# Summing weighted attention channels on TensorE instead of VectorE

### What is the reference?

```python
def wl_step(acc, wl):
    cpm, iw = wl
    m = cpm[None, :, None, None]
    scores = jnp.einsum('bhqd,bhkd->bhqk', Q * m, K * m) * SCALE
    scores = scores * jnp.cos(KERR * scores * scores)
    attn = jax.nn.softmax(scores, axis=-1)
    out = jnp.einsum('bhqk,bhkd->bhqd', attn, V)
    return (acc + out * iw, None)
acc, _ = jax.lax.scan(wl_step, acc0, (cos_pm, interference_weights))
combined = acc / WL_CHANNELS
```

### What does the change do?

TensorE adds the weighted channels. VectorE's weight writes its result to a new tile, shares, and no longer adds it up; eight products with the identity accumulate the channels of a half body in PSUM bank 7, and VectorE transposes that bank. The value products thus have three banks in place of four. Bodies 1 and 2 have six units on VectorE in place of five. The last fold is done in three parts, and the warm-up products ahead of the output are split.

```diff
-WARM_COLD, WARM_LOADED, WARM_OUTPUT, WARM_NORM = 12, 2, 17, 26
+WARM_COLD, WARM_LOADED, WARM_FOLD, WARM_OUTPUT, WARM_NORM = 12, 2, 4, 9, 26
...
+SHARES_AT = 5
...
-OFFLOADED = ((6, 14, 18, 26, 30),) * 3 + ((6, 12, 16, 20, 24, 28),)
+OFFLOADED = ((6, 14, 18, 26, 30),) + ((6, 12, 16, 20, 24, 28),) * 3
...
-        PV = 4
+        PV, PV_BANKS, ATT = 4, 3, 7
...
-                    if jj == 0 and group >= 4:
-                        pe.wait_ge(pv_used, group - 3)
+                    if jj == 0 and group >= PV_BANKS:
+                        pe.wait_ge(pv_used, group - PV_BANKS + 1)
...
+                def add_shares(i, half, first_w, n, count):
+                    pe.wait_ge(weighted, count)
+                    if half == 0 and first_w == 0:
+                        pe.wait_ge(att_turned, i)
+                    to = psum[:, ATT, 0:SEQ].rearrange("p (c s) -> p c s", s=STRIP)
+                    to = to[:, :, (half // 2) * HPP * HD:(half // 2 + 1) * HPP * HD]
+                    for w in range(first_w, first_w + n):
+                        ins = nc.tensor.matmul(to, col(p, "ident"), shares[:, w], start=(half == 0 and w == 0),
+                                               stop=(half == 3 and w == WL // 2 - 1), skip_group_check=True)
+                    ins.then_inc(summed, 1)
...
                         pv(i, c)
+                        if c == SHARES_AT and not first:
+                            add_shares(i - 1, 3, 0, WL // 2, i * 4)
+                        elif c % 8 == SHARES_AT and c > SHARES_AT + 4:
+                            add_shares(i, c // 8 - 1, 0, WL // 2, i * 4 + c // 8)
                 body_loop(body)

                 pe.wait_ge(work_used, LAST_BURST)
+                add_shares(BODIES - 1, 3, 0, 4, BODIES * 4)
+                keep_warm(nc, s, psum[:, 0, :], WARM_FOLD)
+                add_shares(BODIES - 1, 3, 4, 2, BODIES * 4 + 1)
                 keep_warm(nc, s, psum[:, 0, :], WARM_OUTPUT)
+                add_shares(BODIES - 1, 3, 6, 2, BODIES * 4 + 2)
                 pe.wait_ge(att_turned, BODIES)
...
-                    nc.vector.tensor_tensor(both, both, gain[:].rearrange("p w c (j o) -> p (w c) j o", o=1)
-                                            .to_broadcast([P, 64, HPP, HD]), ALU.mult).then_inc(fold_step, 1)
-
-                def tree(i, half):
...
+                    done = i * 4 + half
+                    dve.wait_ge(gain_ready, done + 1)
+                    if done:
+                        dve.wait_ge(summed, done)
+                    nc.vector.tensor_tensor(each, both, gain[:].rearrange("p w c (j o) -> p (w c) j o", o=1)
+                                            .to_broadcast([P, 64, HPP, HD]), ALU.mult).then_inc(weighted, 1)
...
+                    fold(0, WL - 4, 2)
+                    transpose_out(BODIES - 1, WL - 2)
+                    fold(1, WL - 2, 1)
+                    transpose_out(BODIES - 1, WL - 1)
+                    fold(2, WL - 1, 1)
+                    turn_rows(BODIES * 4 + 2)
+
+                def turn_rows(count):
+                    dve.wait_ge(summed, count)
+                    nc.vector.transpose(att_t[:], psum[:, ATT, 0:SEQ]).then_inc(att_turned, 1)
...
-                        if c == 4 and not first:
-                            tree(i - 1, 3)
-                            dve.wait_ge(folded, i * 4)
-                            turn_rows()
-                        elif c % 8 == 4 and c > 4:
-                            tree(i, c // 8 - 1)
+                        if c == SHARES_AT + 2 and not first:
+                            turn_rows(i * 4)
```

More of the change, by code:

```diff
@@ L1217, in attention_phase @@
         pass_done, pv_used, v_ready = sem("pass_done"), sem("pv_used"), sem("v_ready")
-        sums_ready, fold_step, folded = sem("z_ready"), sem("fold_step"), sem("folded")
-        part_ready, att_turned, tail_step = sem("part_ready"), sem("att_turned"), sem("tail_step")
+        sums_ready, gain_ready = sem("z_ready"), sem("gain_ready")
+        weighted, summed, att_turned = sem("weighted"), sem("summed"), sem("att_turned")
         half_out = sem("half_out")
@@ L1231, in attention_phase @@
         gain = sb("gain", [P, WL // 2, 8, HPP])
-        part = sb("part", [P, 8, HPP, HD])
-        att = sb("att", [P, 8, STRIP])
+        shares = sb("shares", [P, WL // 2, 8, HPP * HD])
         att_t = sb("att_t", [P, SEQ])
@@ L1365, in pv @@
                     group = i * WL + c // HPP
-                    if jj == 0 and group >= 4:
-                        pe.wait_ge(pv_used, group - 3)
+                    if jj == 0 and group >= PV_BANKS:
+                        pe.wait_ge(pv_used, group - PV_BANKS + 1)
                     if within == 0:
                         pe.wait_ge(v_ready, (i * PAIRS + h) * 2 + 2)
-                    bank = PV + (c // HPP) % 4
+                    bank = PV + group % PV_BANKS
                     for kc in range(2):
@@ L1497, in vector @@
                 both = flat[:, :, 0:HPP * V1].rearrange("p m (j d) -> p m j d", d=V1)[:, :, :, 0:HD]
+                each = shares[:].rearrange("p w c (j d) -> p (w c) j d", d=HD)
                 def transpose_out(i, g):
@@ L1503, in transpose_out @@
                     if g % 4 == 0 and group:
-                        dve.wait_ge(folded, i * 4 + g // 4)
+                        dve.wait_ge(weighted, i * 4 + g // 4)
                     nc.vector.transpose(turned[:, 2 * (g % 4):2 * (g % 4) + 2].rearrange("p w c s -> p (w c s)"),
-                                        psum[:, PV + g % 4, :]).then_inc(pv_used, 1)
+                                        psum[:, PV + group % PV_BANKS, :]).then_inc(pv_used, 1)
                     if g % 4 == 3 and group != BODIES * WL - 1:
@@ L1515, in transpose_out @@
                                                 sums[:].rearrange("p w c j -> p w (c j)"),
-                                                iw.to_broadcast([P, WL // 2, 8 * HPP]), ALU.mult).then_inc(fold_step, 1)
+                                                iw.to_broadcast([P, WL // 2, 8 * HPP]), ALU.mult).then_inc(gain_ready, 1)
                 def weight(i, half):
-                    n = i * 16 + half * 4
-                    dve.wait_ge(fold_step, n + 1)
-                    nc.vector.tensor_tensor(both, both, gain[:].rearrange("p w c (j o) -> p (w c) j o", o=1)
-                                            .to_broadcast([P, 64, HPP, HD]), ALU.mult).then_inc(fold_step, 1)
@@ L1544, in fold_tail @@
+                    dve.wait_ge(gain_ready, done + 1)
[3 more added lines that the diff above has]
+                                            .to_broadcast([P, 64, HPP, HD]), ALU.mult).then_inc(weighted, 1)
                 def fold_tail():
                     z = flat[:, :, HD:HPP * V1:V1]
-                    to = att[:, :, 16:32].rearrange("p c (j d) -> p c j d", d=HD)
@@ L1548, in fold_tail @@
[L1548 to L1578, removed]
@@ L1579, in fold_tail, with fold @@
-                    turn_rows()
-                def turn_rows():
-                    nc.vector.transpose(att_t[:], att[:].rearrange("p c s -> p (c s)")).then_inc(att_turned, 1)
+                    def fold(part, first_group, groups):
+                        w0, n = 2 * (first_group % 4), 2 * groups
+                        rows = slice(w0 * 8, (w0 + n) * 8)
+                        dve.wait_ge(pv_used, (BODIES - 1) * WL + first_group + groups)
+                        nc.vector.reciprocal(sums[:, w0:w0 + n].rearrange("p w c j -> p (w c) j"),
+                                             z[:, rows]).then_inc(sums_ready, 1)
+                        dve.wait_ge(sums_ready, BODIES * 4 + part)
+                        iw = s.iw16[:, 8 + w0:8 + w0 + n].rearrange("p (w o) -> p w o", o=1)
+                        nc.vector.tensor_tensor(gain[:, w0:w0 + n].rearrange("p w c j -> p w (c j)"),
+                                                sums[:, w0:w0 + n].rearrange("p w c j -> p w (c j)"),
+                                                iw.to_broadcast([P, n, 8 * HPP]), ALU.mult).then_inc(gain_ready, 1)
+                        dve.wait_ge(gain_ready, BODIES * 4 + part)
+                        nc.vector.tensor_tensor(each[:, rows], both[:, rows],
+                                                gain[:, w0:w0 + n].rearrange("p w c (j o) -> p (w c) j o", o=1)
+                                                .to_broadcast([P, 8 * n, HPP, HD]), ALU.mult).then_inc(weighted, 1)
@@ new lines, in fold_tail @@
+                    dve.wait_ge(weighted, BODIES * 4 - 1)
+                    dve.wait_ge(summed, BODIES * 4 - 1)
+                    fold(0, WL - 4, 2)
[7 more added lines that the diff above has]
+                    nc.vector.transpose(att_t[:], psum[:, ATT, 0:SEQ]).then_inc(att_turned, 1)
```

### Where does the old version spend its time?

How to read it: one execution, slowest core, us unless ns; L and a number is a source line. 1 busy time by engine, 2 the same in 40 slices (tenths; PEclk the granted TensorE clock), 3 DMA queues, 4 the chain that set the end, 5 groups by cost and what they waited for, 6 DMA issues and landing times.

```text
span 529.0 us, 8422 instructions; the slowest of 8 cores (524.1 to 529.0 us)
## 1 busy us (share of the span) xinstructions
PE 404.6 (76%) x3325; PEld 158.2 (30%) x3325; DVE 479.1 (91%) x630; ACT 481.7 (91%) x394; POOL 14.7 (3%) x32
## 2 busy tenths in 40 slices
PE   7979699877676797776777977767766666666996
PEld 5545433322122233222222232222221111112753
DVE  6884798999999999999999999999999899996665
ACT  3765499999999999999999999999999999998385
POOL 4013000000000000000000000000000000000100
PEclk9995589999999999999999999999999999999999
DMA  6000000000000000000000000000000000000001
GB/s 170 2 0 1 1 1 1 1 1 1 1 0 1 1 1 2 1 1 0 1 1 0 2 1 2 0 1 1 0 1 1 1 2 1 0 1 1 1 2 42
DMA packets 1768, 3.32 MB, mean 6 GB/s; under 512 B 192, under 2 KB 1216, under 8 KB 1728
## 3 DMA queue, kind: packets, MB, share of 16 engines
q1 hardware_dynamic: 1728, 2.77, 1.9%
HBM read 2.25 MB, written 0.52 MB: 5 GB/s over the span
## 4 chain that ended last, share of the span: by engine, by line
ACT 57%; issue 20%; PE 13%; ACTq 6%; DVE 2%; DMA 1%; POOL 0%; SPq 0%; POOLq 0%; DVEq 0%
ACT ex L1276 56%; ACTq L1264 6%; PE ffn_psum_a L376 1%; PE ffn_psum_c L618 1%; DMA x<-in_x_dram 1%; PE ffn_psum_a L618 1%; PE ffn_psum_a L599 1%; PE ffn_psum_c L627 1%; PE att_psum L463 1%; PE ffn_psum_c L637 1%; PE ffn_psum_a L627 1%; PE ffn_psum_c L646 1%; PE ffn_psum_a L646 1%; PE ffn_psum_c L599 1%; PE ffn_psum_a L637 1%
## 5 line engine op out<-in xcount | busy, mean ns | idle before, releaser
L1276 ACT ACTIVATE ex<-st 128x2048 f32<-128x2048 f32 x235 | 423.9, 1897 | 0.2 <-issue 0.2
L1374 PE MATMUL att_psum<-ex,v_now 128*32 128x512 f32 x2048 | 245.1, 601 | 109.2 <-ACT ex L1276 108.9
L1374 PEld LDWEIGHTS att_psum<-ex,v_now 128*32 128x32 f32 x2048 | 54.0, 109 | 256.3 <-ACT ex L1276 177.4
L1505 DVE STREAM_TRANSPOSE turned<-att_psum 128x512 f32<-128x512 f32 x64 | 44.8, 705 | 5.2 <-PE att_psum L1374 3.9
L1486 DVE SCALAR_TENSOR_TENSOR frac<-frac,bits 128x2048 f32<-128x2048 f32 x21 | 48.1, 2289 | 0.4
L1493 DVE SCALAR_TENSOR_TENSOR ex<-ex,frac 128x2048 f32<-128x2048 f32 x21 | 48.0, 2288 | 0.3
L1482 DVE SCALAR_TENSOR_TENSOR ex<-frac 128x2048 f32<-128x2048 f32 x21 | 47.5, 2261 | 0.1
L1432 DVE TENSOR_REDUCE peak<-att_psum 128x4 f32<-128x1024 f32 x28 | 33.3, 1215 | 0.0
L1446 DVE COPY st<-att_psum 128x1024 f32<-128x1024 f32 x28 | 33.2, 1217 | 0.1
L1474 DVE TENSOR_SCALAR bits<-st,chan_bits 128x2048 uint32<-128x2048 f32 x21 | 26.7, 1271 | 0.9
L1478 DVE TENSOR_SCALAR frac<-bits 128x2048 uint32<-128x2048 uint32 x21 | 25.8, 1228 | 0.7
(11 more groups left out here) (194 smaller groups left out, 414.9 us busy)
## 6 DMA issues: line engine op xcount, KB each, us to landing
groups<-in_groups_dram SPq DMA_DIRECT2D x1, 656.0 KB, 7.9
x<-in_x_dram SPq DMA_DIRECT2D x4, 128.0 KB, 4.5
out_dram<-x SPq DMA_DIRECT2D x4, 128.0 KB, 1.7
early<-in_early_dram SPq DMA_DIRECT2D x1, 392.0 KB, 6.7
late<-in_late_dram SPq DMA_DIRECT2D x1, 320.0 KB, 8.2
params<-in_params_dram SPq DMA_DIRECT2D x1, 313.0 KB, 4.8
```

Source lines behind the costliest of these rows:

```text
L1276: nc.scalar.activation(ex[:, slot].rearrange("p b k q -> p (b k q)"), st[:, pair, c % HPP].rearrange("p b q -> p (b q)"), ACT.Exp, scale=s ...
L1374: ins = nc.tensor.matmul(psum[STRIP * b:STRIP * (b + 1), bank, :], v_now[:, b, kc, h * HPP + jj, :], ex[:, slots[0]:slots[1] + 1:slots[1] ...
L1505: nc.vector.transpose(turned[:, 2 * (g % 4):2 * (g % 4) + 2].rearrange("p w c s -> p (w c s)"), psum[:, PV + g % 4, :]).then_inc(pv_used, 1)
```

### What were the times without the change?

| | |
|---|---|
| Time, median of 3 runs (range) | 530.37 us (529.2 to 534.28) |
| The profiled execution's own time | 530.78 us |
| Its span in the profile, slowest core | 529.0 us |
| Busy: ScalarE, VectorE, TensorE | 481.7, 479.1, 404.6 us |
| Exponential units: ScalarE, VectorE | 235, 21 |
| Stretch 300 to 400 us of core 0, busy: ScalarE, VectorE, TensorE | 100.00, 98.44, 71.75 us |
| The six passes of a VectorE unit (lines 1474, 1478, 1482, 1486, 1490, 1493) | 1271 + 1228 + 2261 + 2289 + 1202 + 2288 = 10,539 ns |
| The small additions of the fold (lines 1537, 1539, 1542) | 2.3 + 2.0 + 2.0 us |
| TensorE's idle time before value products, on ScalarE | 108.9 us in 92 waits |

### What was expected?

The prediction took ScalarE's back-to-back exponentials to bound the attention stage, with VectorE hardly less full. It summed 530.4 - 3.6 (exponentials) + 0.5 (stall) + 1.3 (tail) = 528.6 us, range 525.0 to 533.0 us.

### Faster or slower?

Slower: a run takes 2.5% more time than it did.

The changed kernel takes 544.42 us (median of 4 runs, 542.97 to 556.18), the kernel before 532.33 us beside it. The ratio is 1.0248 with a 95% interval of 1.0191 to 1.0304: about 2.5%, or 13 us, slower. The profiled execution took 542.97 us, its span is 541.2 us.

The account below looks back on a forecast made before the run.

Parts of the forecast that it names:

- VectorE's lag: Head groups 1 and 2: VectorE gains 10.5, loses 6.0 us, ScalarE's part shrinks 1.8 us; VectorE falls back about 6 us each.
- 4.5 us given back in body 0: Head group 0: VectorE gives 4.5 us back, having started its channel sum 4.0 us behind cell 4's value products.
- slots and banks absorb two cells more: Attention stage: six exponential slots and three banks absorb a VectorE lag of about two cells more.
- 0.5 us of stall: Attention stage: the allowance for stall, 0.5 us added to the time.
- strongest way to a slower kernel: Groups 1 and 2: three banks and VectorE-TensorE waits pass VectorE's lag to ScalarE; about 536 us; slower by over 1%: 0.11.
- The banks: Groups 1 and 2: three value-product banks, with VectorE-TensorE waits, could pass VectorE's lag to ScalarE; about 536 us.
- The exponentials saved: Attention stage: two exponential units leave ScalarE, saving 2 x 1.81 = 3.6 us on the path.
- The longer tail: Before the output: warm-up and identity products, transpose and hand-over take 5.4 us against 4.1 us, 1.3 us longer.
- 2.7 us lighter: VectorE overall: takes 21.1 us more, loses 17.5 us of channel sums and 6.3 us of small additions.
- The identity products: TensorE: 128 added products of about 0.21 us each, estimated from the products of the last stage.
- TensorE's gaps: TensorE before value products: gaps of 1.7 us each hold the added identity products.

### Why was the prediction wrong?

The forecast was 528.6 us, a change within 1%; the kernel took 544.4 us and was 2.5% slower than before.

In the words used here a body is the attention over one group of four heads, a cell is the thirty-second part of a body, a unit is one exponential of 128x2048 values, and a burst is a set of TensorE products that prepares the next body and that VectorE must evacuate.

**The main cause** is the sixth exponential unit on VectorE in each of bodies 1 and 2. With the two units taken back, and everything else of the change kept, the kernel took 531.94 us (ratio 1.0027) and ScalarE's waiting fell from 14.1 to 0.2 us. With the new list of units as the only change to the old kernel it took 556.19 us (ratio 1.0472) and ScalarE waited 24.8 us. With one of the two units moved to body 3, which prepares no next body, the ratio was 1.0107 and the waits stood in body 2 alone, 6.7 us.

**The step that failed** is the one on VectorE's lag: that it falls back by about 6 us in each of two bodies, that 4.5 us given back in body 0 come off, that slots and banks absorb two cells more, and that 0.5 us of stall remain. ScalarE waited 13.9 us more. The 6 us in a body were not far off. By the traces VectorE has 109.0 us to do in such a body (98.4 us with five units, and 10.5 us), ScalarE 104.6 us (58 units, 1.80 us apart): 4.4 us too much, 8.8 us in both, an estimate. What failed is what was set against it, and what was left out.

- **Time given back ahead cannot be saved.** VectorE can't evacuate what TensorE hasn't made. From 100 to 210 us, ahead of the first stall, it idled 5.3 us, where the kernel before idled 1.7 us, so most of the freed 4.5 us was spent as idle time.
- **The limit is not two cells.** At cell 12 a second score burst needs the evacuation of the burst just ahead. TensorE stopped for 4.29 us once VectorE began that evacuation 5.37 us behind the start of cell 11's value products (0.45 us in the kernel before), and with it the value products behind that burst.
- **The order within a body was not looked at.** The new units 12 and 16 put 15.3 us of passes on VectorE between cells 5 and 11 of body 1 ahead of its evacuation (one whole unit, 10.5 us, and three passes of the next, 1.3 + 1.2 + 2.3 us), where the old list put 8.3 us (five passes of one unit). VectorE was then busy 64.2 of 65 us, and idled 3.3 us in the 47 us behind them.

No run put six units at other cells of bodies 1 and 2, so it is not shown how the 5.1 us beyond the count by bodies (13.9 - 8.8) divide between the order of the units and the hand-overs.

As its strongest way to a slower kernel the forecast named this mechanism, with 536 us. It had the right engines and bodies, but charged 7.5 us of lag where ScalarE waited 14.1 us, and gave a kernel slower by over 1% a chance of 0.11.

**The banks** for value products, three in place of four, were named there as a part of the cause. In the changed kernel they are not one that can be separated out: with a fourth bank, and the sums left out to make room for it, the ratio was 1.0245, the same. But with three banks as the only change to the old kernel it was 1.0192. The traces show the old channel sum ahead of the transpose on VectorE that frees a bank, and TensorE waited 49.6 us for such transposes; with the sums moved and 21 units it waited 2.6 us. The guess that the slack of the old kernel would cover three banks was wrong; the moved sums make room for them.

**The clock** follows. TensorE's granted clock fell to 0.50 in its 4.29 us wait, and value products took 3.64 in place of 1.92 us. With warm-up products in the long waits the clock was 0.98 in place of 0.91 from 200 to 400 us; the ratio was 1.0165, and ScalarE still waited 12.5 us. How much of the 13 us is the clock's stays open (4 us by the ratios, 1.6 us by the waits, with some of the low clock left).

**The other terms.** The exponentials saved were put at 3.6 us. Their spacing holds: 88 units in a row took 158.78 us, 1.80 us each. ScalarE's busy time fell by 2.1 us only (423.9 to 421.8 us), and about 1 us of the difference is this: a unit takes 1.9 us and overlaps the next by 0.1 us, and each of the ten pauses loses such an overlap. The longer tail was put at 1.3 us and measured 1.5 us (7.44 in place of 5.95 us from the last value products to the output); no run tested it by itself. VectorE was to end 2.7 us lighter and ended 4.6 us lighter (479.1 to 474.5 us). The identity products were put at 0.21 us each and the traces show 0.26 (33.1 us over 128). TensorE's gaps were put at 1.7 us each, but the page before has 108.9 us in 92 waits, 1.2 us each; the products do fit, as ScalarE waited 0.2 us with the units taken back.

### What carries over to other kernels?

When two engines are both nearly full, balance them over the stretch between two points at which one must wait for the other, not over the stage: here the stage as a whole had room on VectorE (busy 408 of 436 us), two of its four bodies had not (109.0 us of work beside 104.6 us), and within each of these the loss was made in some 65 us. Before moving work, find the tightest hand-over on the way, and ask how late the other engine may be there. Slack that lies ahead of the tight place is idle time, unless the engine can really work ahead; and removing one of several hand-overs to the same late engine moves the wait to the next.

### What did the runs show of the hardware that was not expected?

The granted clock fell in the wait itself. TensorE was busy 3.66 us in one stretch of 5 us, 1.80 us in the next, and stood at 0.50 in the third; with 152 warm-up products in such waits, 20.3 us in all, it was 0.98 in place of 0.91 over 200 to 400 us, and ScalarE waited 12.5 in place of 14.1 us. The three VectorE passes that take two tensor operands took 2.26 to 2.29 us each for 128x2048, the three that take one 1.19 to 1.28 us; the three slow ones are 65% of a unit's 10.5 us.
